# Causal attention with the mask and the row maximum in one VectorE operation per head, and a reordered loop over head pairs

**Profile.** The page is one execution under the profiler, slowest core; times in us unless marked ns, Lnnn a source line. Parts: engine busy times, 40 slices in busy tenths (PEclk is TensorE's granted clock), DMA queues, the critical chain, the costliest instruction groups (busy, mean ns, idle before and its releaser), DMA issues.

```text
span 321.4 us, 5615 instructions; the slowest of 8 cores (303.7 to 321.4 us)
## 1 busy us (share of the span) xinstructions
PE 299.9 (93%) x1853; PEld 189.1 (59%) x1853; DVE 213.8 (67%) x674; ACT 174.9 (54%) x351; POOL 152.5 (47%) x217
## 2 busy tenths in 40 slices
PE   7789999999999979989799999999998999999994
PEld 7443333334444556667577768889644655577883
DVE  3599987979677969999989442202558877864200
ACT  2685555667656595555345653624756566643421
POOL 1393666557973568897897730000005345350000
PEclk9968888888888888888668999999999999999999
DMA  3792321404866747468997003900000000000000
GB/s 78 227 314 117 149 97 70 197 33 146 286 173 184 195 107 191 111 186 210 315 261 243 4 2 75 310 3 2 1 0 0 2 0 2 0 4 0 2 0 16
DMA packets 27187, 34.64 MB, mean 108 GB/s; under 512 B 2581, under 2 KB 22549, under 8 KB 25621
## 3 DMA queue, kind: packets, MB, share of 16 engines
q1 hardware_dynamic: 26886, 34.15, 35.1%
q10 hardware_dynamic: 272, 0.13, 0.1%
HBM read 25.68 MB, written 8.60 MB: 107 GB/s over the span
## 4 chain that ended last, share of the span: by engine, by line
PE 39%; POOL 10%; DVE 6%; issue 5%; ACT 1%; POOLq 0%; DVEq 0%; ACTq 0%
PE banks L1252 13%; PE banks L1454 4%; POOL det L1082 4%; PE banks L1226 3%; PE banks L1438 3%; PE banks L1428 2%; PE banks L763 2%; PE banks L1278 2%; POOL early L1083 2%; POOL early L1063 2%; POOL wide L1083 2%; PE banks L1401 2%; DVE banks L1630 2%; PE banks L728 1%; PE banks L1460 1%
## 5 line engine op out<-in xcount | busy, mean ns | idle before, releaser
L248 PE MATMUL banks<-wide,valueT 128*128 128x512 f32 x128 | 72.0, 714 | 0.0
L1737 POOL TENSOR_SCALAR pr<-pr,rs,sg 128x512 f32<-128x512 f32 (+1 forms) x32 | 21.0, 667 | 72.3 <-DVE rs L1645 72.3
L248 PEld LDWEIGHTS banks<-wide,valueT 128*128 128x128 f32 x128 | 27.9, 225 | 39.8 <-issue 39.8
L972 DVE TENSOR_TENSOR det<-banks,ring 128x1024 f32<-128x1024 f32 x32 | 38.5, 1217 | 7.0 <-POOL wide L1083 5.2
L636 POOL TENSOR_TENSOR spare<-spare 128x512 f32<-128x512 f32 (+3 forms) x40 | 27.4, 686 | 22.6 <-ACT spare L268 20.2
L394 DVE SCALAR_TENSOR_TENSOR banks<-ring,beta,banks 128x64 f32<-128x64 f32 x128 | 35.6, 278 | 0.0
L852 ACT COPY early<-banks 128x512 f32<-128x512 f32 x32 | 18.8, 589 | 30.3 <-PE banks L731 30.3
L391 DVE TENSOR_TENSOR banks<-banks,bc 128x64 f32<-128x64 f32 x128 | 28.9, 226 | 6.2 <-ACT ring L238 6.0
L1082 POOL TENSOR_TENSOR det<-det 128x256 f32<-128x256 f32 x32 | 23.4, 732 | 13.2 <-DVE det L972 10.2
L1252 PE MATMUL banks<-bc 128*128 128x256 f32 x128 | 28.6, 380 | 0.0
L397 DVE TENSOR_TENSOR ring<-ring,banks 128x64 f32<-128x64 f32 x128 | 27.3, 213 | 0.0
(11 more groups left out here) (226 smaller groups left out, 576.2 us busy)
## 6 DMA issues: line engine op xcount, KB each, us to landing
ring<-psi SPq DMA_DIRECT2D x15, 768.0 KB, 7.7
psi<-ring SPq DMA_DIRECT2D x7, 1024.0 KB, 3.9
wide<-in_w_bc SPq DMA_DIRECT2D x4, 1024.0 KB, 12.0
bc<-in_f_h SPq DMA_DIRECT2D x2, 1024.0 KB, 11.5
wide<-in_f_h SPq DMA_DIRECT2D x2, 1024.0 KB, 9.9
psi<-ring SPq DMA_DIRECT2D x2, 512.0 KB, 3.5
bc<-in_wkv SPq DMA_DIRECT2D x1, 1024.0 KB, 10.2
bc<-in_f_w SPq DMA_DIRECT2D x3, 256.0 KB, 7.0
```

What stands on the lines that cost most here:

```text
L248: mm = pe.matmul(k.bank[6 - g % 2 * 2 + u][:], m["valueT"][:, c, t * P:(t + 1) * P], w_bc[:, c, o:o + 4 * HN], start=(c == 0), stop=(c == 1))
L972: dve.tensor_tensor(pp[:, q % 2].rearrange("p (i b k c n) -> p i b k c n", b=2, k=2, c=2, n=N), sc.unsqueeze(4).broadcast_to([P, G4, 2, 2, ...
L1737: pool.tensor_scalar(row, row, rs[:, g % 2, sl, h:h + 1], sg[:, sl, hd:hd + 1], ALU.mult, ALU.mult).then_inc(s["scaled"], 1)
```

**Starting point.**

| what | us |
|---|---|
| median of 3 executions (lowest to highest) | 309.11 (308.46 to 342.95) |
| span of the profiled execution, slowest core (core 0, mean granted clock 0.897) | 321.4 |
| span of its core 3 (granted clock 1.000) | 304.7 |
| busy on the slowest core: TensorE, VectorE, ScalarE, GpSimd | 299.9, 213.8, 174.9, 152.5 |

**Task.**

```python
x = rmsnorm(layernorm(x), norm_w)
q = x @ Wq
k, v = jnp.split(x @ Wkv, 2, axis=-1)                 # 16 heads of 64
sim = jnp.einsum('bhid,bhjd->bhij', q, k) * 64 ** -0.5
sim = jnp.where(causal_mask, -finfo.max, sim)
attn = jax.nn.softmax(sim, axis=-1)
out = jnp.einsum('bhij,bhjd->bhid', attn, v) * gates  # gates = sigmoid(x @ Wg)
x = x_in + out @ Wout
```

**Change tried.** Mask and maximum of a unit become two `tensor_tensor_reduce`, one per head: out = -(scores + mask), accumulated by minimum, so that the accumulator is the negated maximum, and ScalarE multiplies by -1 in the exponential. For a long unit the mask is 512 wide, with zeros in the first half. ScalarE now waits for each head by itself. The scores of both slots are made one after the other at the top of the loop, and keys and queries are projected two pairs ahead. The product with the values moves from the keys' bank to the upper half of bank 2, whose lower half holds short scores. The sums for the residual (`part`, `xs`) move from the end of VectorE's first turn to before the loop. TensorE's gate matmuls move behind the first scores, and more of the products with the output weights move into the last turn.

```diff
-    wg, nw, mask = cut(HEADS), cut(1), cut(2 * P)
+    wg, nw, seen = cut(HEADS), cut(1), cut(4 * P)
+    mask = seen[:, 2 * P:]
+    HUGE = 3e38
...
-    TR, OB, PJ, O = (k.bank[4], k.bank[5]), k.bank[6], k.bank[7], (k.bank[2], k.bank[7])
+    TR, KB, PJ, O = (k.bank[4], k.bank[5]), k.bank[6], k.bank[7], (k.bank[6], k.bank[7])
+    VO = k.bank[2][:, ROWS:]
...
         def project_k(g):
-            pe.matmul(OB[:], wkv[:, g * P:(g + 1) * P], xT[:]).then_inc(s["k_ready"], 1)
+            pe.wait_ge(s["k_taken"], g)
+            pe.matmul(KB[:], wkv[:, g * P:(g + 1) * P], xT[:]).then_inc(s["k_ready"], 1)
...
-        pe.wait_ge(s["loaded"], 48)
-        for sl in range(SLOTS):
-            mm = pe.matmul(GT[:, sl * HEADS:(sl + 1) * HEADS], xq[:, sl * P:(sl + 1) * P], wg)
-        mm.then_inc(s["g_ready"], 1)
         for g in range(PAIRS):
             scores(g, LONG)
+            scores(g, 0)
+            if g == 0:
+                gates()
+                project_k(1)
+                project_q(1)
+                pe.wait_ge(s["v_taken"], EARLY)
+                value_chunk(EARLY, TR[0])
+                pe.wait_ge(s["gate"], 1)
+                value_chunk(EARLY + 1, TR[1])
+            elif g <= 2:
+                pe.wait_ge(s["q_taken"], g + 2)
+                value_chunk(EARLY + 1 + g, PJ)
             if g >= 2:
                 values(g - 2)
-            if g < 2:
-                value_chunk(EARLY + 3 * g, PJ)
-            if g == 1:
-                pe.wait_ge(s["v_taken"], EARLY + 3)
             if g > 0:
                 turn(g - 1, LONG)
-            if 2 <= g < PAIRS - 1:
-                project_q(g + 1)
-            if g + 1 < PAIRS:
...
-                project_k(g + 1)
...
-            scores(g, 0)
...
+            if g + 2 < PAIRS:
+                project_k(g + 2)
+                if 0 < g <= 2:
+                    pe.wait_ge(s["v_taken"], EARLY + 2 + g)
+                project_q(g + 2)
             if g == PAIRS - 1:
-
-                for c in range(PAIRS - 2):
-                    add_pair(1, c)
+                for c in range(PAIRS - 3):
+                    for sl in (1, 0):
+                        add_pair(sl, c)
             if g > 0:
                 turn(g - 1, 0)
+        for sl in (1, 0):
+            add_pair(sl, PAIRS - 3)
         turn(PAIRS - 1, LONG)
         values(PAIRS - 2)
         turn(PAIRS - 1, 0)
-
-        pe.wait_ge(s["exped"], 2 * UN)
-        for c in range(PAIRS - 2):
-            add_pair(0, c)
...
         def exponentials(g, sl):
             n = unit(g, sl)
-            act.wait_ge(s["neg"], n + 1)
...
             for h in range(2):
-                act.activation(pr[sl][:, g % 2, h], S[sl][:, h], ACT.Exp, bias=nm[:, g % 2, sl, h:h + 1],
+                act.wait_ge(s["neg"], 2 * n + h + 1)
+                act.activation(pr[sl][:, g % 2, h], S[sl][:, h], ACT.Exp, scale=-1.0, bias=nm[:, g % 2, sl, h:h + 1],
                                accum_out=sm[:, g % 2, sl, h:h + 1]).then_inc(s["exped"], 1)
...
         for g in range(PAIRS + 1):
-            if 1 < g < PAIRS:
+            if 0 < g <= 2:
+                take_v(EARLY + 1 + g, PJ)
+            if g < PAIRS:
                 exponentials(g, LONG)
...
             if g > 0:
                 copy_turned(g - 1, LONG)
-            if g + 1 < PAIRS:
-                take_k(g + 1)
+                if g + 2 < PAIRS:
+                    take_k(g + 2)
+            if g < PAIRS:
+                exponentials(g, 0)
             if g == 0:
-                take_v(EARLY + 1, TR[0])
-                exponentials(g, LONG)
-                take_v(EARLY + 2, TR[1])
+                take_v(EARLY, TR[0])
+                take_v(EARLY + 1, TR[1])
+                take_k(2)
             if g > 0:
                 copy_turned(g - 1, 0)
-            if g < PAIRS:
-                exponentials(g, 0)
...
-        def hide(g, sl):
-
-            dve.wait_ge(s["s_ready"], unit(g, sl) + 1)
-            last = S[sl][:, :, (SEEN[sl] - 2) * P:SEEN[sl] * P]
-            dve.tensor_tensor(last, last, mask.unsqueeze(1).broadcast_to([P, 2, 2 * P]), ALU.add).then_inc(s["masked"], 1)
-
-        def maximum(g, sl):
+        def hide_and_maximum(g, sl):
 
             n = unit(g, sl)
-            dve.wait_ge(s["masked"], n + 1)
+            dve.wait_ge(s["s_ready"], n + 1)
+            if g == 0:
+                dve.wait_ge(s["cleared"], 1)
             if g >= 2:
                 dve.wait_ge(s["exped"], 2 * (n - 2 * SLOTS) + 2)
-            dve.tensor_reduce(nm[:, g % 2, sl], S[sl], AX.X, ALU.max, negate=True).then_inc(s["neg"], 1)
+            for h in range(2):
+                dve.tensor_tensor_reduce(out=S[sl][:, h], in0=S[sl][:, h], in1=seen[:, (LONG - sl) * 2 * P:], scale=-1.0, scalar=HUGE,
+                                         op0=ALU.add, op1=ALU.min, accum_out=nm[:, g % 2, sl, h:h + 1]).then_inc(s["neg"], 1)
...
         for g in range(PAIRS + 2):
             if g < PAIRS:
-                hide(g, LONG)
-                maximum(g, LONG)
+                hide_and_maximum(g, LONG)
+            if 2 <= g != PAIRS:
+                take_values(g - 2)
+            if g < PAIRS:
+                hide_and_maximum(g, 0)
...
             if 0 < g <= PAIRS:
-                invert(g - 1, 0)
-            if 2 <= g != PAIRS:
-                take_values(g - 2)
-            if 0 < g <= PAIRS:
                 copy_turned(g - 1, LONG)
             if g == PAIRS:
                 take_values(g - 2)
-            if 0 < g < PAIRS:
+            if g < PAIRS:
                 invert(g, LONG)
-            if g + 1 < PAIRS:
-                take_q(g + 1)
-            if g < PAIRS:
-                hide(g, 0)
-                maximum(g, 0)
-            if g == 0:
-                invert(g, LONG)
+            if g + 2 < PAIRS:
+                take_q(g + 2)
             if 0 < g <= PAIRS:
                 copy_turned(g - 1, 0)
...
+            if g < PAIRS:
+                invert(g, 0)
```

More of the change, by code:

```diff
@@ L1303, in keep_warm @@
             for _ in range(products):
-                pe.matmul(k.bank[6][:, 0:P], k.ident[:], k.ident[:])
+                pe.matmul(k.bank[2][:, FW:FW + P], k.ident[:], k.ident[:])
         keep_warm(WARM)
@@ L1372, in attention @@
         "loaded", "xT", "half", "xq", "part", "xs", "g_ready", "gate",
-        "one", "sg", "v_ready", "v_taken", "q_ready", "q_taken", "k_ready", "k_taken", "s_ready", "masked", "neg", "exped",
+        "one", "sg", "v_ready", "v_taken", "q_ready", "q_taken", "k_ready", "k_taken", "s_ready", "cleared", "neg", "exped",
         "rec", "scaled", "tr0", "tr1", "copied0", "copied1", "pv_ready", "taken", "o_ready", "added")}
@@ L1400, in project_k @@
         def project_k(g):
-            pe.matmul(OB[:], wkv[:, g * P:(g + 1) * P], xT[:]).then_inc(s["k_ready"], 1)
+            pe.wait_ge(s["k_taken"], g)
+            pe.matmul(KB[:], wkv[:, g * P:(g + 1) * P], xT[:]).then_inc(s["k_ready"], 1)
         def first_keys(h):
-            mm = pe.matmul(OB[:, h * FW:(h + 1) * FW], wkv[:, 0:P], xT[:, h * FW:(h + 1) * FW])
+            mm = pe.matmul(KB[:, h * FW:(h + 1) * FW], wkv[:, 0:P], xT[:, h * FW:(h + 1) * FW])
             if h == 1:
@@ L1409, in project_q, with gates @@
         def project_q(g):
+            if g > 0:
+                pe.wait_ge(s["q_taken"], g)
             pe.matmul(PJ[:, 0:ROWS], wq[:, g * P:(g + 1) * P], xq[:]).then_inc(s["q_ready"], 1)
+        def gates():
+            pe.wait_ge(s["loaded"], 48)
+            for sl in range(SLOTS):
+                mm = pe.matmul(GT[:, sl * HEADS:(sl + 1) * HEADS], xq[:, sl * P:(sl + 1) * P], wg)
+            mm.then_inc(s["g_ready"], 1)
         def value_chunk(j, bank):
@@ L1423, in scores @@
             else:
-                pe.wait_ge(s["v_taken"], 1 if sl == LONG else EARLY)
+                pe.wait_ge(s["v_taken"], 1 if sl == LONG else EARLY - 1)
             for h in range(2):
@@ L1432, in turn @@
             n = unit(g, sl)
+            if n == 0:
+                pe.wait_ge(s["v_taken"], EARLY + 2)
             for h in range(2):
@@ L1443, in values @@
             pe.wait_ge(s["v_taken"], EARLY + (2 if g < PAIRS // 2 else 4))
-            pe.wait_ge(s["k_taken"], min(g + 3, PAIRS))
             if g > 0:
@@ L1453, in values @@
                     c0 = (2 * g + h) * DHEAD
-                    mm = pe.matmul(OB[64 * h:64 * h + 64, first:ROWS], v[:, j, c0:c0 + DHEAD], prT[:, g % 2, h, j, first:],
+                    mm = pe.matmul(VO[64 * h:64 * h + 64, first:ROWS], v[:, j, c0:c0 + DHEAD], prT[:, g % 2, h, j, first:],
                                    start=(j == 0), stop=(j == TILES - 1))
@@ L1492, in _ @@
         value_chunk(EARLY - 1, VB[EARLY - 1])
-        pe.wait_ge(s["loaded"], 48)
-        for sl in range(SLOTS):
-            mm = pe.matmul(GT[:, sl * HEADS:(sl + 1) * HEADS], xq[:, sl * P:(sl + 1) * P], wg)
-        mm.then_inc(s["g_ready"], 1)
         for g in range(PAIRS):
             scores(g, LONG)
+            scores(g, 0)
```

(68 more changed lines are left out.)

**Forecast.** TensorE was taken as the bound, busy 6.12 of 6.42 us per steady pair. Steady pairs 1.8 us, first pairs about 1 and the end 0.2 sum to 3.0 us, 309.1 to about 306.1; predicted 306.0 us, range 303.8 to 309.3.

**After the run.** Faster: a run takes 1.7% less time than it did.

The kernel after took 302.37 us (median of 4 runs, 302.24 to 302.74), the kernel before 308.78 us beside it (median of 4 runs, 306.81 to 342.95). The ratio is taken over the runs that no lower clock of a die prolonged, and it is 0.9834, with a 95% interval of 0.9802 to 0.9865; that is 4.2 to 6.1 us less with 5.1 us in the middle (0.0166 x 307.5, and 307.5 is 302.37 / 0.9834). The profiled execution of after took 302.74 us, with spans of 299.4 to 301.0 us per core and a granted clock of 0.993 or more.

What follows compares the result with a forecast made beforehand.

Steps and rivals of the forecast that it cites:

- VectorE's load: Masks and maxima in each steady pair: 3.3 us falls to 2.2 us, so VectorE's busy time falls to about 4.0 us.
- The steady pair: Attention's steady state: TensorE's 0.30 us wait for VectorE's copy ends, 6.42 to 6.1 us per pair, 1.8 us over six.
- Perhaps another 0.1: TensorE in each steady pair: making both score units in succession saves perhaps 0.1 us of change between shapes.
- would need shorter matmuls: TensorE overall: without any wait it gives only about 4 us, so a gain above 2% (6.2 us) needs shorter matmuls.
- The count of pairs: Attention's steady state: 0.3 us counted for six steady pairs, 1.8 us; the wait itself was read as 1.5 us over five.
- The first pairs: First two pairs: TensorE idles 1.4 us during VectorE's residual sums; moving these ahead returns about 1 us.
- The end: End of the attention: a gain of perhaps 0.2 us.
- The level: Whole kernel before the change: taken as 309.1 us, the start from which the 3.0 us were subtracted.
- The other side: VectorE per pair: fused operation takes 1.3 us per head at 512 columns, kernel 314.5 us; chance 0.05 for over 2% slower.

**Why the prediction was too cautious.**

The forecast was 306.0 us, 3.0 us less than before, in a range of 303.8 to 309.3; the measured time is 302.37 us. The direction was right and the size was not. The main cause of the gain is in the attention, which fell from 62.33 to 57.95 us because TensorE's idle time went down by 2.4 us and its busy time for the same matmuls by 2.0 us. Either half of the change gets most of it: the fused operation alone brought the attention to 58.89 us (3.44 less), the new order without the fusion to 59.21 (3.12 less, with the residual sums moved), both together 4.38 less. They overlap because both remove the same waits of TensorE for VectorE's work. What only the order brings is busy time: the fusion alone left TensorE busy for 57.97 of the old 58.44 us, and both together for 56.45.

- **VectorE's load.** Expected was 5.04 down to about 4.0 us per pair, at the price of a mask addition per fused operation. The price was right: the four fused operations of a pair take 2.26 us against 2.2 forecast. In all, VectorE is busy for 4.28 us of a steady pair of the kernel after; where the other 0.2 us lie was not followed. That VectorE matters only through the wait that it ends was right for the steady pair.
- **The steady pair: the step that failed.** It said 6.1 us instead of 6.42: the wait of 0.30 us given back, and TensorE's own work "the same". "Perhaps another 0.1" for making both score groups in succession did not even enter the sum. Measured were 5.78 us, 0.64 less. With the fused operation alone a pair took 6.05 us, so the wait was worth 0.37 us, 0.30 of idle time and 0.07 of overlap between matmuls. With the order changed as well it took 5.78, another 0.27 us, with no idle time in either. When, in the new order, the short scores were put apart again, behind the long unit's transposes, the pair took 6.35 us with the same matmuls. Of the difference, 0.26 us came with a new wait, and 0.30 us stood at the borders between shapes: 0.10 more from the transposes to what follows, 0.10 more for the keys' projection, 0.10 more for two score groups instead of one. The forecast took busy time for work that cannot shrink ("would need shorter matmuls"), but part of it was the cost of going between 64-row score matmuls and 128-row ones. The Trainium skill, TensorEngine Tiling (Array Packing), Key Properties, says that changing the tiling mode drains TensorE; the trace agrees in kind, with 0.93 us from the transposes' start to a projection's and 1.03 us to the short scores'.
- **The count of pairs.** The forecast gave back 0.3 us in six pairs, but the trace of before shows five such waits, 1.5 us in all. This slip made the sum larger, not smaller, and it hid a little of the miss.
- **The first pairs.** About 1 us was forecast, from moving the residual sums ahead. Moving them alone in the kernel before gave 1.19 us, so the reading of the chain was right for that kernel. But in the kernel after, putting them back cost nothing (57.94 us), and the fused operation alone, with the sums in their old place, took the stretch from the first scores to the first product with the values from 14.15 to 12.58 us. The same idle time had two remedies, each nearly enough by itself. The first pairs gave about 1.5 us, so the size forecast was too small, and it stood on a cause that was not needed.
- **The end.** 0.2 us was forecast. From the first product with the values to the fifth, four steady pairs gave 4 x 0.64 = 2.5 us. The first pairs, up to the first product with the values, took 0.24 us longer (17.48 against 17.24), but they already hold 1.7 us of work of later pairs, by estimate from 0.86 for a projection of keys, 0.43 for one of queries and 0.43 for short scores (1.49 - 1.06, the spacing of the joint group and of the long one); that makes about 1.5 us of gain. The rest of the 4.38 us, about 0.4, is the end. The turn in which no keys and queries are left to project, ahead of the last pair's scores, still has 0.54 us without TensorE work in after.
- **The level.** The forecast started from 309.1 us. The measured ratio puts the kernel before at 307.5 us. Of the 3.6 us between forecast and time, 1.6 come from that start (309.1 - 307.5), 1.4 from the attention (4.4 against 3.0), and the other 0.6 is not in the attention. On core 3 the stretch ahead of it is 0.04 us shorter than before (214.79 and 214.75) and the one behind it the same (23.83 us), and the interval of the ratio (4.2 to 6.1 us) already covers 4.4; nothing here shows that the change did it. The range's lower end at 303.8 left no room for either.
- **The other side.** The case for slower was a fused operation of 1.3 us per head at 512 columns. It came out at 0.70 and 0.73 us, and the case fell.

**What to carry to other kernels.**

Busy time of TensorE at matmuls of changing shape is not a floor. Read the spacing from start to start next to each kind of neighbour: the order that groups the two sets of 64-row matmuls saved 0.27 us in a pair of 6.05 us, without one matmul less. A wait also costs a little more than its idle time: 0.30 us of idle time were worth 0.37. When several remedies aim at the same idle time, their gains don't add: 3.4 us (the fused operation alone) and 3.1 us (the rest of the change alone) made 4.4 together, and moving the residual sums, worth 1.2 us alone, was worth nothing beside them. A faster operation off the critical path can still be worth its place when a copy queued behind it on the same engine is what the bottleneck waits for.

**What the hardware showed that was not expected.**

The fused operation is two rows in the trace, the main one and a read of the accumulator (142 ns in the mean). The Trainium skill, VectorE: DVE Perf Modes, section Two Vector instructions with no wait between them, says that an operation with an accumulator output is two instructions; the trace agrees. The next operation does not wait for the sum of their durations. A long unit in the kernel after, on VectorE:

```profile
243.40 0.70 DVE L1634 CUSTOM_DVE_ANT_0 banks<-banks,spare 128x512 f32<-128x512 f32 x1 [0.17 <-PE banks L1439]
...
244.01 0.14 DVE L1634 DVE_READ_ACCUMULATOR2_ANT nm<- 128x1 f32 x1
244.01 0.73 DVE L1634 CUSTOM_DVE_ANT_0 banks<-banks,spare 128x512 f32<-128x512 f32 x1
...
244.66 0.14 DVE L1634 DVE_READ_ACCUMULATOR2_ANT nm<- 128x1 f32 x1
```

The second head starts 0.61 us after the first, in the same moment as the first accumulator's read, and both maxima are out at 244.80, 1.40 us after the start. The mask and the maximum of a long unit took 0.69 + 1.22 us before. At 512 columns, one pass with both operations (0.70 and 0.73 us) costs what the mask addition alone costs (0.69 us).

At a border between shapes TensorE's weight load no longer starts ahead of its matmul. The keys' projection behind transposes of the same 128 rows, in the kernel after, and behind 64-row scores, in the kernel after with the short scores put apart:

```profile
246.07 0.30 PEld L1405 LDWEIGHTS banks<-xT,bc 128*128 128x128 f32 x2
246.18 1.02 PE L1405 MATMUL banks<-xT,bc 128*128 128x512 f32 x2
```
```profile
257.65 0.30 PEld L1405 LDWEIGHTS banks<-xT,bc 128*128 128x128 f32 x2 [0.33 <-issue]
257.65 1.13 PE L1405 MATMUL banks<-xT,bc 128*128 128x512 f32 x2
```

The load leads by 0.11 us in the first case and by nothing in the second, and the projection takes 0.86 and 0.96 us from start to start. The two go together; that the late load is all of the 0.10 us is not shown.
